# A recurrent scan step's outputs in two unequal parts, with one strided turn and one scan instruction each

**Trace summary.** The page is one execution under the profiler, slowest core; times in us unless marked ns, Lnnn a source line. Parts: engine busy times, 40 slices in busy tenths (PEclk is TensorE's granted clock), DMA queues, the critical chain, the costliest instruction groups (busy, mean ns, idle before and its releaser), DMA issues.

```text
span 5187.7 us, 202341 instructions; the slowest of 8 cores (5157.7 to 5187.7 us)
## 1 busy us (share of the span) xinstructions
PE 4414.0 (85%) x81180; PEld 2802.5 (54%) x81180; DVE 2708.3 (52%) x10871; ACT 1379.8 (27%) x2136; POOL 1277.4 (25%) x2672
## 2 busy tenths in 40 slices
PE   6758877888989898888989898888989898988976
PEld 1335554655555565655556565655555565656543
DVE  1457755555555555555455555555555555555510
ACT  1020356222222222222221322222222222322033
POOL 1121223213141313223141313222131413132112
PEclk9889999999999999999999999999999999999988
DMA  7224366130403122131303122221304032221244
GB/s 207 90 82 128 107 203 173 55 104 29 126 23 104 55 76 83 50 93 39 116 23 112 47 83 76 60 83 48 111 21 124 33 94 65 67 81 56 90 139 150
DMA packets 227346, 454.64 MB, mean 88 GB/s; under 512 B 55664, under 2 KB 56304, under 8 KB 223280
## 3 DMA queue, kind: packets, MB, share of 16 engines
q1 hardware_dynamic: 221312, 416.14, 26.3%
q0 software_dynamic: 5104, 25.55, 1.8%
HBM read 407.56 MB, written 33.55 MB: 85 GB/s over the span
## 4 chain that ended last, share of the span: by engine, by line
PE 61%; DVE 15%; issue 7%; DMA 4%; DVEq 3%; ACT 3%; POOLq 1%; ACTq 0%; POOL 0%; SPq 0%
PE ps_sc L1008 38%; PE ps_f L1108 9%; DVE s_tp L740 8%; PE ps_p L1131 8%; DVE y_s L743 5%; DMA xg<-x 2%; PE ps_p L1073 2%; DVEq L746 2%; PE ps_f L1034 2%; PE ps_f L1110 1%; PE ps_f L1076 1%; DVE s_dec L732 1%; ACT sfc L922 1%; DMA h<-W_fc 1%; DVEq L741 1%
## 5 line engine op out<-in xcount | busy, mean ns | idle before, releaser
L1008 PE MATMUL ps_sc<-wrT,y_s 128*2 128x256 bf16 x65504 | 2168.4, 274 | 548.3 <-DVE y_s L743 481.9
L1008 PEld LDWEIGHTS ps_sc<-wrT,y_s 128*2 128x2 bf16 x65504 | 1465.0, 84 | 1286.9 <-issue 1141.9
L740 DVE STREAM_TRANSPOSE s_tp<-ps_sc 128x256 f32<-128x256 f32 x2047 | 921.9, 450 | 1399.1 <-PE ps_sc L1008 1376.9
L560 POOL TENSOR_SCALAR y_fm<-y_s 128x16 bf16<-128x16 bf16 x2048 | 528.3, 258 | 3287.1 <-DVE y_s L743 3247.4
L743 DVE TENSOR_TENSOR_SCAN y_s<-s_tp,s_cst 128x16 bf16<-128x16 f32 x4094 | 648.9, 200 | 161.8 <-issue 13.2
L1155 PE MATMUL ps_sc<-wrT,wgT 128*128 128x256 bf16 x4656 | 644.9, 275 | 0.0
L1108 PE MATMUL ps_f<-actT,wring 128*128 128x256 bf16 x4096 | 535.3, 275 | 17.8 <-ACT sfc L922 16.4
L736 DVE TENSOR_TENSOR s_cst<-s_dec,uv_st 128x32 f32<-128x32 f32 x2047 | 450.5, 220 | 161.6 <-issue 10.6
L732 DVE TENSOR_TENSOR s_dec<-y_s,dec 128x32 f32<-128x32 bf16 x2047 | 437.8, 214 | 182.2 <-issue 9.7
L1131 PE MATMUL ps_p<-wring,h 128*128 128x512 bf16 x2048 | 528.2, 386 | 2.7 <-DMA wring<-wqpr_h 2.7
L1155 PEld LDWEIGHTS ps_sc<-wrT,wgT 128*128 128x128 bf16 x4656 | 392.6, 98 | 210.2 <-issue 173.7
(11 more groups left out here) (186 smaller groups left out, 2544.9 us busy)
## 6 DMA issues: line engine op xcount, KB each, us to landing
wring<-wqfc_h SPq DMA_DIRECT2D x512, 256.0 KB, 3.0
wring<-wqpr_h SPq DMA_DIRECT2D x512, 256.0 KB, 2.9
h<-W_fc SPq DMA_DIRECT2D x64, 512.0 KB, 4.0
h<-W_proj SPq DMA_DIRECT2D x64, 512.0 KB, 4.1
wmodf<-wmod POOLq DMA_DIRECT2D x24, 1024.0 KB, 7.2
xg<-x SPq DMA_DIRECT2D x32, 512.0 KB, 4.0
x<-x SPq DMA_DIRECT2D x32, 512.0 KB, 3.5
out<-x SPq DMA_DIRECT2D x32, 512.0 KB, 3.0
```

Of the source, the lines that this page charges most:

```text
L560: gp.tensor_scalar(y_fm[:, h0:h0 + 16], y_s[:, 32 * (t % 4) + 1:32 * (t % 4) + 32:2], 1.0, None, op0=ALU.mult).then_inc(s_hist, 1)
L740: ve.transpose(s_tp[:, 16:272], ps_sc[:, o:o + 256])
L1008: mm = te.matmul(ps_sc[32 * j:32 * j + 2, o:o + 256], y_s[:, yk:yk + 17:16], wrT[:, k * D + 256 * j:k * D + 256 * (j + 1)], start=(k == 0) ...
```

**Starting point.**

| What | Value |
|---|---|
| time, median of 3 runs | 5190.98 us (5186.79 to 5195.63) |
| span of the profiled execution, slowest core | 5187.7 us |
| mean granted TensorE clock, by die | 0.978 and 0.976 |
| TensorE busy, VectorE busy | 4414.0 us (85%), 2708.3 us (52%) |
| chain that ended last | TensorE 61%, VectorE 15%, issue 7% |
| of it, the step's matmuls (L1008), turn (L740), scans (L743) | 38%, 8%, 5% |
| the step's weight loads (L1008), mean of one | 84 ns |
| the step's matmuls (L1008), mean of one | 274 ns |

**Reference program.**

```python
h = layernorm(x) * (1 + ca) + sa
z = sigmoid(h @ Wg.T + bg)
# 2048 dependent steps:
#   y_t = f * y_{t-1} + (1 - f) * z_t * (h_t - (y_{t-1} @ Wr.T + br))
x = x + ga * (layernorm(y) * ln_w + ln_b) @ Wo.T + bo * ga     # attention part
h = layernorm(x) * (1 + cb) + sb
x = x + gb * ffn(h)   # 1024 -> 4096 -> 1024, GELU, weights rounded to 8 bits, LoRA of rank 16
```

**Patch.** The outputs of a step are computed in two parts. Of the 256 columns of a column tile, the first 160 (five k-tiles of the next state) are accumulated over all eight k in PSUM bank 0, then the other 96 in bank 1: 64 matmuls instead of 32, with the state loaded as weights for each part. Each part has one turn, which writes every second element of `s_tp`, and one scan over both batch rows, which writes with a stride of 384 elements into the history `y_h` itself. The next step's matmuls wait for the first scan alone, and from the sixth k on for the second. The copy of GpSimd is gone; the decay product covers 16 elements instead of 32; `uv_st` has its slots in the new order. `Wo` is no longer scaled in the setup: GpSimd multiplies the projected block by `ga` instead, before it adds it to x. The spare matmuls, four instead of six, write into other banks, and some steps have none.

```diff
+KA = 5
+K0, KN = (0, KA), (KA, KC - KA)
...
-            for k in range(KC):
-                ve.tensor_tensor(woT[:, (b * KC + k) * D:(b * KC + k + 1) * D], woF[:, k * D:(k + 1) * D],
-                                 ga_rep, op=ALU.mult)
...
+        h = int(k >= KA)
+        return 2 * K0[h] + KN[h] * b + k - K0[h]
+
+    def yrow(k, b):
+
+        return (2 * yi(k, b) + 1) * RL
...
-    def hist_gpsimd(gp, t):
...
         gp.wait_ge(s_att, 4 * c + i + 1)
+        gp.tensor_tensor(tp, tp, ga_rep[:, b * D + hh * 512:b * D + (hh + 1) * 512], op=ALU.mult)
         gp.wait_ge(s_xa, 2 * c + b + 1)
-        gp.tensor_tensor(xs, xs, tmpo[:, (i % 2) * 512:(i % 2 + 1) * 512], op=ALU.add).then_inc(s_wev, 1)
+        gp.drain()
+        gp.tensor_tensor(xs, xs, tp, op=ALU.add).then_inc(s_wev, 1)
...
+    def turn_vector(ve, t, h):
+
+        tp = s_tp[:, 64 * K0[h]:64 * (K0[h] + KN[h])].rearrange("p (r k s) -> p k r s", r=32, s=2)
+        ve.wait_ge(s_mb if h else s_ma, t)
+        ve.transpose(tp[:, :, :, 1], ps_sc[:, 512 * h:512 * h + 32 * KN[h]]).then_inc(s_tb if h else s_ta, 1)
+
+    def scan_vector(ve, t, h):
+
+        m, n = 4 * K0[h], 4 * KN[h]
+        y0 = m * RL + t % RL
+        ve.tensor_tensor_scan(y_h[:, y0:y0 + (n - 1) * RL + 1:RL], s_tp[:, 64 * K0[h]:64 * K0[h] + n],
+                              s_cst[:, m:m + n], 0.0, ALU.mult, ALU.add).then_inc(s_yb if h else s_ya, 1)
+
     def step_vector(ve, t):
...
-        ve.tensor_tensor(s_dec[:], y_s[:, prev:prev + 32], dec2[:], op=ALU.mult)
+        ve.tensor_tensor(s_dec[:, 1:32:2], y_h[:, y1:y1 + 30 * RL + 1:2 * RL], dec2[:], op=ALU.mult)
...
         ve.tensor_tensor(s_cst[:], s_dec[:], uv_st[:, uv:uv + 32], op=ALU.add)
-        if t >= 4:
-            ve.wait_ge(s_hist, t - 3)
-        ve.wait_ge(s_mm, t)
-        ve.transpose(s_tp[:, 16:272], ps_sc[:, o:o + 256])
-        ve.drain()
-        for g in range(2):
-            ve.tensor_tensor_scan(y_s[:, cur + 16 * g:cur + 16 * g + 16],
-                                  s_tp[:, g:g + 241:16], s_cst[:, 16 * g:16 * g + 16],
-                                  0.0, ALU.mult, ALU.add).then_inc(s_y, 1)
+        turn_vector(ve, t, 0)
+        turn_vector(ve, t, 1)
+        ve.wait_ge(s_ta, t)
+        scan_vector(ve, t, 0)
+        ve.wait_ge(s_tb, t)
+        scan_vector(ve, t, 1)
         ve.drain()
...
     def step_tensor(te, t):
+        for h in range(2):
+            for k in range(KC):
+                if h == 0 and k == 0:
+                    te.wait_ge(s_ya, t)
+                if h == 0 and k == KA:
+                    te.wait_ge(s_yb, t)
+                yk, kb = yrow(k, 0) + (t - 1) % RL, 2 * RL * KN[int(k >= KA)]
+                for j in range(4):
+                    c0 = k * D + 256 * j + 32 * K0[h]
+                    mm = te.matmul(ps_sc[32 * j:32 * j + 2, 512 * h:512 * h + 32 * KN[h]],
+                                   y_h[:, yk:yk + kb + 1:kb], wrT[:, c0:c0 + 32 * KN[h]],
+                                   start=(k == 0), stop=(k == KC - 1), skip_group_check=True)
+                    if k == KC - 1 and j == 3:
+                        mm.then_inc(s_mb if h else s_ma, 1)
...
-        for i in range(6):
-            te.matmul(ps_sc[:, o:o + 256], wgT[:, i * 128:(i + 1) * 128], wrT[:, i * 256:(i + 1) * 256],
+        if w < 2 or (w == 2 and po < 2) or 22 <= po < 66:
...
+            o = ps_p[:, 1536:1792]
+        elif po < 2 or 12 <= po < 22:
...
+        else:
+            return
+        for i in range(4):
+            te.matmul(o, wgT[:, i * 128:(i + 1) * 128], wrT[:, i * 256:(i + 1) * 256],
                       start=True, stop=True, skip_group_check=True)
```

More of the change, by code:

```diff
@@ L60, in build_program @@
     wgT = A("wgT", [128, KC * D], BF16)
-    woT = A("woT", [128, NB * KC * D], BF16)
+    woT = A("woT", [128, KC * D], BF16)
+    ga_rep = A("ga_rep", [128, NB * D], F32)
     gb_rep = A("gb_rep", [128, NB * D], F32)
@@ L71, in build_program @@
     modc = A("modc", [128, 64], F32)
-    dec2 = A("dec2", [128, 32], F32)
+    dec2 = A("dec2", [128, 16], F32)
     id_b = A("id_b", [128, 128], BF16)
@@ L105, in build_program @@
     lnbb = gb_rep
-    ga_rep, lst_b, rowt = wmodf[:, 0:D], wmodf[:, D:D + 640], wmodf[0:2, 2 * D:4 * D]
+    lst_b, rowt = wmodf[:, D:D + 640], wmodf[0:2, 2 * D:4 * D]
     s_one, s_iota, s_id = S("s_one"), S("s_iota"), S("s_id")
@@ L213, in setup_vector @@
         ve.tensor_scalar(vecs[:, OM:OM + 8], vecs[:, DF:DF + 8], -1.0, 1.0, op0=ALU.mult, op1=ALU.add)
-        for bb in range(2):
-            ve.tensor_copy(dec2[:, 16 * bb + 1:16 * bb + 16:2], vecs[:, DF:DF + 8])
+        for h in range(2):
+            for b in range(NB):
+                d0 = 2 * K0[h] + KN[h] * b
+                ve.tensor_copy(dec2[:, d0:d0 + KN[h]], vecs[:, DF + K0[h]:DF + K0[h] + KN[h]])
         for k in range(KC):
@@ L246, in setup_vector @@
         for k in range(KC):
-            ve.tensor_tensor(woF[:, k * D:(k + 1) * D], woF[:, k * D:(k + 1) * D], ps_p[:, 0:1024],
+            ve.tensor_tensor(woT[:, k * D:(k + 1) * D], woF[:, k * D:(k + 1) * D], ps_p[:, 0:1024],
                              op=ALU.subtract)
@@ L252, in setup_vector @@
             ve.wait_ge(s_gar, b + 1)
-            ve.tensor_copy(ga_rep, ps_p[:, 0:1024])
+            ve.tensor_copy(ga_rep[:, br], ps_p[:, 0:1024])
             ve.tensor_copy(gb_rep[:, br], ps_p[:, 1024:2048])
             ve.drain().then_inc(s_gav, 1)
-            ve.tensor_tensor(bo_rep[:, br], ga_rep, bo_keep[:], op=ALU.mult)
+            ve.tensor_tensor(bo_rep[:, br], ga_rep[:, br], bo_keep[:], op=ALU.mult)
             ve.tensor_tensor(bp_rep[:, br], gb_rep[:, br], bp_keep[:], op=ALU.mult)
-            for k in range(KC):
-                ve.tensor_tensor(woT[:, (b * KC + k) * D:(b * KC + k + 1) * D], woF[:, k * D:(k + 1) * D],
-                                 ga_rep, op=ALU.mult)
             ve.drain()
@@ L380, in build_program @@
         c.__exit__(None, None, None)
-    UV, YH = 4096, 2048
+    UV, RL = 4096, 384
     uv_st = A("uv_st", [128, 2 * UV], BF16)
-    y_fm = A("y_fm", [128, 3 * YH], BF16)
-    y_s = A("y_s", [128, 4 * 32], BF16)
-    s_tp = A("s_tp", [128, 514], F32)
+    y_h = A("y_h", [128, 32 * RL], BF16)
+    s_tp = A("s_tp", [128, 512], F32)
     s_dec = A("s_dec", [128, 32], F32)
@@ L411, in build_program @@
     mxc = h3[:, 4096:4352].bitcast(F32)
-    s_y, s_mm, s_hist = S("s_y"), S("s_mm"), S("s_hist")
+    s_ya, s_yb, s_ma, s_mb = S("s_ya"), S("s_yb"), S("s_ma"), S("s_mb")
+    s_ta, s_tb = S("s_ta"), S("s_tb")
     s_gx, s_gs, s_gv, s_gd, s_gm, s_gn, s_gt, s_ge = (
@@ L434, in yi, with uv_slots @@
     def yi(k, b):
-        return 8 * b + k
+        h = int(k >= KA)
+        return 2 * K0[h] + KN[h] * b + k - K0[h]
+    def yrow(k, b):
+        return (2 * yi(k, b) + 1) * RL
+    def uv_slots(c, e, s):
+        i, n = 2 * yi(e, 0) + s, 2 * KN[int(e >= KA)]
+        uv3 = uv_st[:, (c % 2) * UV:(c % 2 + 1) * UV].rearrange("p (t x) -> p x t", x=32)
+        return uv3[:, i:i + n + 1:n, :]
     def granules(po):
@@ L552, in main_sync @@
         sy.wait_ge(s_out, 16 * 2 * NCH)
-    def hist_gpsimd(gp, t):
[L556 to L561, removed]
     def uv_gpsimd(gp, c, e):
         n = 8 * c + e
-        uv3 = uv_st[:, (c % 2) * UV:(c % 2 + 1) * UV].rearrange("p (t x) -> p x t", x=32)
-        cu = 2 * e
         gp.wait_ge(s_ge, 2 * c + 2)
@@ L571, in uv_gpsimd @@
         gp.wait_ge(s_u, n + 1)
-        gp.tensor_tensor(uv3[:, cu + 1:cu + 18:16, :], hmp[:].rearrange("p (b t) -> p b t", b=NB),
-                         uv3[:, cu:cu + 17:16, :], op=ALU.mult)
+        gp.tensor_tensor(uv_slots(c, e, 1), hmp[:].rearrange("p (b t) -> p b t", b=NB),
+                         uv_slots(c, e, 0), op=ALU.mult)
         gp.drain().then_inc(s_uv, 1)
@@ L589, in att_gpsimd @@
         b, hh, o = i // 2, i % 2, (c % 2) * 2 + i // 2
-        xs = x1[:, o * D + hh * 512:o * D + (hh + 1) * 512]
+        xs, tp = x1[:, o * D + hh * 512:o * D + (hh + 1) * 512], tmpo[:, (i % 2) * 512:(i % 2 + 1) * 512]
         gp.wait_ge(s_att, 4 * c + i + 1)
+        gp.tensor_tensor(tp, tp, ga_rep[:, b * D + hh * 512:b * D + (hh + 1) * 512], op=ALU.mult)
         gp.wait_ge(s_xa, 2 * c + b + 1)
-        gp.tensor_tensor(xs, xs, tmpo[:, (i % 2) * 512:(i % 2 + 1) * 512], op=ALU.add).then_inc(s_wev, 1)
+        gp.drain()
+        gp.tensor_tensor(xs, xs, tp, op=ALU.add).then_inc(s_wev, 1)
     def out_gpsimd(gp, c, i):
@@ L616, in main_gpsimd @@
             for po in range(128):
-                if w < NCH:
-                    hist_gpsimd(gp, 128 * w + po)
                 if w == 1:
@@ L725, in gram_vector @@
         ve.drain()
+    def turn_vector(ve, t, h):
[7 more added lines that the diff above has]
+                              s_cst[:, m:m + n], 0.0, ALU.mult, ALU.add).then_inc(s_yb if h else s_ya, 1)
     def step_vector(ve, t):
-        prev, cur, o = 32 * ((t - 1) % 4), 32 * (t % 4), 512 * (t % 2)
         uv = (t // 128 % 2) * UV + (t % 128) * 32
```

(62 more changed lines are left out.)

**Estimate beforehand.** The scan sets the pace, each step waiting for the last. Savings of 165 us in some 920 steps, 27 in feed-forward steps, about 10 in other unit steps and 19 in setup, together about 220, gave 4970 us, range 4850 to 5130.

**Effect.** Run time went up by 14.6%.

The changed kernel takes 5965.86 us (median of four runs, 5952.2 to 5988.82) against 5193.31 us (median of four): it is 772.55 us slower. The ratio that was worked out from the runs is 1.1461, with a 95% interval of 1.1391 to 1.1531.

The account below looks back on a forecast made before the run.

Parts of the forecast that it names:

- The wait after a step's matmuls: Between feed-forward units, matmul end to next matmul start: shrinks from 1.07 to about 0.79 us.
- the prediction made 0.18: Net gain per step between the feed-forward units: about 0.18 us less in some 920 steps (165 us).
- The turn of 96 columns: Transpose after a step's last matmul: estimated 0.28 us, from 0.45 us for 256 columns with about 0.18 us fixed.
- The array time of twice as many matmuls: Step matmuls on TensorE: 8 x 0.07 + 8 x 0.05 us instead of 8 x 0.11, 0.08 us more.
- the way to a slower kernel that the prediction named: Step matmuls: sixteen narrow groups at 84 ns cost about 1.5 us, time about 5690 us; slower overall 0.16.
- The step that failed: Step matmuls: twice as many over the same columns, set against the shorter wait at 0.08 us more.
- The gain in the feed-forward steps: Steps where TensorE is nearly full: 0.03 us less in each of 896 steps (27 us).
- The 19 us from the scaling of `Wo`: End of the setup: sixteen scalings of 1.22 us each fall away, saving 19 us.
- The clock, named as the smaller risk: Thinner spare work may let the clock fall; no size or separate chance given, slower overall 0.16.

**Why the prediction was wrong.**

**The wait after a step's matmuls was read rightly.** The prediction let it shrink from 1.07 to 0.79 us, since the larger turn and the second scan leave the path. In an undisturbed step after the change it is 0.74 us (matmuls end at 2707.56, the next begin at 2708.30), and the step takes 1.81 us against 2.12, where 1.94 had been expected (0.28 us less wait and 0.08 us more array time make 0.20 us, from which the prediction made 0.18). The turn of 96 columns was taken as 0.28 us and the scan as 0.20; the profile has means of 0.352 and 0.286 us, but operations in a row overlap in part (two turns in 0.69 us, two scans in 0.44).

**The array time of twice as many matmuls was read rightly too, and on the safe side.** 0.08 us more was expected; the 64 took 1.07 us where 32 took 1.05. With that the way to a slower kernel that the prediction named, narrow groups that cannot start faster than the 84 ns of a weight load, falls: sixteen groups in 1.07 us are 67 ns each. The kernel became slower in another way than the one that had been feared.

**The step that failed is the price of the added instructions.** The prediction said "Against that stand twice as many matmuls over the same columns" and priced them by array time alone. Each of them is two more instructions that have to reach TensorE. They come in packets of 16 KB; packets rose from 651 to 1156, and their median distance during the scan fell from 6.97 to 4.67 us. TensorE ran dry: 775 stops in the middle of a step, 822 us in all on the slowest core (16.9 us before), half of which end 1.31 to 1.47 us after a packet has landed (for random moments this would be 1.19 to 3.56 us). **This is the main cause: the added TensorE instructions arrive too late.** The kernel before with nothing but its step matmuls split, 64 instead of 32, took 5946 us, as slow as the whole change (5966 us), at an unchanged clock of 0.976. The changed kernel with 32 matmuls of twice the width, which leaves out half of the product but streams the same columns, took 5046 us; with 48 matmuls it took 5284 us. The Trainium skill (Runtime: NRT & Kernel Launch, Instruction fetch mechanics) describes a stream of 16 KiB blocks of 256 instructions, with which the 18.94 MB in 1156 packets and the 256 instructions to a packet during the scan agree; it also calls that fetch hidden behind the engine's own pace of issue. That does not hold in this kernel, where the stops show it at 598 us of waits on "issue"; the measurement decides.

That the stops belong to the packets, and not to the matmuls themselves, is seen in where they stand: between the ends of two neighbouring ones TensorE ran 256 instructions, as many as one packet brings, or a multiple of 256 (within 4 in 99.7% of the cases).

A count shows how the load grew. During the scan TensorE ran 80 instructions for a step before and 142 after (matmuls, weight loads and semaphore waits). The distance of 4.67 us is no limit by itself, since packets follow each other as the steps use them up, and single distances go down to 3.27 us. What the records show is how late a packet sets out. At the stops that end 1.2 to 1.65 us after a landing, TensorE ran only 46 more weight loads after the packet had started (median), and went on 2.53 us after that start. At the pace of an undisturbed new step, 68 weight loads in 1.81 us, 46 of them last 1.2 us; at that of a step before, 38 in 2.12 us, they would last 2.6 us. This is an estimate, and it takes a packet to set out equally early in the kernel before, which no run shows; by it the old kernel just hid the delivery, and the new one cannot.

**The gain in the feed-forward steps, taken as 0.03 us each, was lost to the stops.** In the changed kernel with 32 wider matmuls these steps took 2.09 and 2.13 us in the two layers, against 2.18 and 2.26 before: without the stops there was a gain. Starved, they took 2.69 and 2.61 us, in 896 steps some 385 us more than before (448 x 0.51 + 448 x 0.35): half of the loss lies in the stage that the prediction held for nearly neutral.

**The 19 us from the scaling of `Wo` did not appear.** The weight loads of the first step begin 313.7 to 321.9 us after the start of the eight cores' executions, against 308.7 to 320.3 us before. The change clears the larger history `y_h` ahead of the scan, one instruction of 10.3 us, which the prediction left out; what used up the rest stays open.

**The clock, named as the smaller risk, did fall, but it is not the main cause.** The granted clock fell from 0.98 to 0.92 and 0.89 in the profiled execution, but the kernel before with its matmuls split lost nearly as much at 0.976, and two executions of the changed kernel at 0.941 to 0.950 still took 5952 and 5960 us. With 32 wider matmuls, and so without the starvation, the changed kernel had 0.943 to 0.948, and lost 69 us against the kernel before in the two stages of thinner spare work. How much of the 5966 us the clock costs was not separated.

**What to carry to other kernels.**

When a change splits instructions without adding work, price the supply of instructions beside the array time: count an engine's instructions for each step of the loop, and look at how closely the packets of the instruction queue already follow each other. Here 80 instructions of TensorE for a step of 2.1 us were harmless, and 142 for a step of 1.8 us made stops of about 1 us. Waits that end with "issue" in the middle of a run of equal matmuls are the sign of it; in the run with 32 matmuls of twice the width, which leaves out half of the product, it was gone.

**What the runs showed of the hardware that was not expected.**

64 matmuls with weights of their own, in four column tiles, run in 1.00 to 1.07 us, one every 16 to 17 ns: the array takes them, and the supply does not. Resuming takes long: a stopped TensorE goes on 1.39 us (median) after the packet has landed in the changed kernel and 1.40 us in the kernel before with its matmuls split, and the packet itself takes 1.1 us.

In the profiled execution of the changed kernel the granted clock had a third value, 0.81, for about 0.8 ms on the cores of die 0 and about 1.8 ms on those of die 1. It also stands in the profile with 48 matmuls, for 0.3 to 0.4 ms on die 1, and not in those of the kernel before, of its split and of the change with 32 matmuls. It costs little here: the medians of the two dies' spans, 5930.0 and 5975.9 us, differ by 0.8%, and the two executions of the same kernel with 0.941 to 0.950 on all cores took 5952 and 5960 us against 5989. Since executions of one kernel differ in this, it seems to belong to the execution more than to the kernel; what brings it on stays open. So does why an instruction packet sets out no earlier.
